# One scan product for both directions in a bidirectional state-space feed-forward, with a new order of its input chunks

**Profile.** How to read it: one execution, slowest core, us unless ns; L and a number is a source line. 1 busy time by engine, 2 the same in 40 slices (tenths; PEclk the granted TensorE clock), 3 DMA queues, 4 the chain that set the end, 5 groups by cost and what they waited for, 6 DMA issues and landing times. The chain is left out here.

```text
span 1900.3 us, 43767 instructions
## 1 busy us (share of the span) xinstructions
PE 1378.7 (73%) x14812; PEld 987.8 (52%) x14886; DVE 1122.9 (59%) x2714; ACT 879.3 (46%) x1861; POOL 820.9 (43%) x924
## 2 busy tenths in 40 slices
PE   3578836989899898998989989757940001999980
PEld 3467624455564555645556455436840001999970
DVE  6478845565756657565575665446863110777764
ACT  2467725454554545444454453225731111776650
POOL 0288813160431605225052160412705775677770
PEclk9699957899999999998999999787555555999995
DMA  4390020000000000000000000020001112444438
GB/s 120 45 156 3 0 101 1 1 2 2 1 2 1 2 1 1 2 1 2 1 2 2 1 2 1 1 105 7 1 0 38 52 54 68 133 137 139 138 101 265
DMA packets 105978, 80.28 MB, mean 42 GB/s; under 512 B 11036, under 2 KB 100648, under 8 KB 105206
## 3 DMA queue, kind: packets, MB, share of 16 engines
q1 hardware_dynamic: 88694, 57.37, 12.5%
q0 software_dynamic: 8704, 16.93, 2.5%
q10 hardware_dynamic: 8448, 4.20, 0.7%
HBM read 33.62 MB, written 31.74 MB: 34 GB/s over the span
## 5 line engine op out<-in xcount | busy, mean ns | idle before, releaser
L1241 POOL TENSOR_TENSOR t_b_sw<-t_b_E,t_b_rZ 128x512 f32<-128x512 f32 x64 | 66.7, 1042 | 398.0 <-DVE t_b_rZ L1064 396.6
L2004 POOL DMA_INDIRECT moe_outs<-t_f_yo,t_f_XR x144 | 173.4, 1204 | 78.2 <-issue 56.6
L1913 PE MATMUL PS<-t_IDB,t_f_XR 128*128 128x128 bf16 x288 | 28.2, 221 | 184.4 <-DMA t_f_XR<-moe_rows 183.7
L1851 POOL DMA_INDIRECT moe_rows<-t_d_XR,t_d_pos x128 | 122.8, 959 | 75.3 <-issue 40.3
L1928 PE MATMUL PS<-t_f_xT,t_d_wall 128*128 128x256 bf16 x432 | 118.8, 275 | 1.9 <-issue 1.8
L1247 POOL TENSOR_TENSOR t_b_swb<-t_b_sw,t_b_swb 128x512 bf16<-128x512 f32 x64 | 73.8, 1153 | 104.3 <-ACT t_b_swb L1326 103.2
L1929 PE MATMUL PS<-t_f_xT,t_d_wall 128*128 128x256 bf16 x432 | 118.4, 274 | 0.0
L1930 PE MATMUL PS<-t_f_xT,t_d_wall 128*128 128x256 bf16 x432 | 118.3, 274 | 0.0
L1913 PEld LDWEIGHTS PS<-t_IDB,t_f_XR 128*128 128x128 bf16 x288 | 19.4, 99 | 185.6 <-DMA t_f_XR<-moe_rows 185.6
L881 PE MATMUL PS<-t_b_sth,t_b_winl 128*128 128x512 bf16 x287 | 108.8, 379 | 0.8
L879 PE MATMUL PS<-t_b_sth,t_b_winh 128*128 128x512 bf16 x287 | 109.0, 380 | 0.1
(11 more groups left out here) (385 smaller groups left out, 4683.5 us busy)
## 6 DMA issues: line engine op xcount, KB each, us to landing
t_f_wt<-t_d_wall SPq DMA_DIRECT2D x72, 192.0 KB
moe_rows<-t_a_fill SPq DMA_DIRECT2D x1, 9360.0 KB, 68.8
t_f_XR<-moe_rows SPq DMA_DIRECT2D x72, 130.0 KB
t_g_y<-moe_outs SPq DMA_DIRECT2D x32, 256.0 KB, 6.0
t_X<-in_x SPq DMA_DIRECT2D x8, 512.0 KB, 7.4
out_x<-t_X ACTq DMA_DIRECT2D x16, 256.0 KB, 6.0
t_d_w<-in_dw SPq DMA_DIRECT2D x1, 3072.0 KB, 14.3
t_b_WinT<-in_bWin SPq DMA_DIRECT2D x1, 2336.0 KB, 8.8
```

The lines of the kernel that those rows point to most:

```text
L1851: pool.indirect_dma_start(XS, bass.IndirectOffsetOnAxis(pos[:, k, b:b + 1], 0), XR[:, r, k, j, :], None).then_inc(s_sc[r], 16)
L2004: pool.indirect_dma_start(YS, bass.IndirectOffsetOnAxis(XR[:, r, j, P:P + 1].bitcast(I32), 0), yo[:, r, j, :], None, bounds_check=2 * C["B ...
```

**Timings so far.**

- time, median of 3 runs: 1899.39 us (1897.98 to 1899.96)
- the profiled execution: 1902.14 us, span 1900.3 us
- TensorE matmul busy: 1378.7 us (73%)
- VectorE busy: 1122.9 us (59%)
- ScalarE busy: 879.3 us (46%)
- GpSimd busy: 820.9 us (43%)
- front softmax product on GpSimd (L1241): 64 of 1042 ns, idle before them 398.0 us
- its low half on GpSimd (L1247): 64 of 1153 ns, idle before them 104.3 us

**Reference program.**

```python
def _hydra(u, in_w, conv_w, conv_b, dt_bias, A_log, Dp, fcD_w, norm_w, out_w):
    zxbcdt = u @ in_w.T
    z, xBC, dt = ...                       # 512, 512 + 64 + 64, 8 + 8 columns
    dt = softplus(dt + dt_bias)            # forward heads, and flipped backward heads
    xBC = silu(conv3(xBC) + conv_b)
    x, Bm, Cm = ...
    # forward and flipped backward scan, in float32:
    #   h = h * exp(dt * -exp(A_log)) + dt * B x ;  y = C h
    y = shift(y_fw) + shift(y_bw)
    y = y + x * repeat(x @ fcD_w.T + Dp, 64)          # skip term
    yg = y * silu(z)
    yg = yg * rsqrt(mean(yg ** 2) + 1e-5) * norm_w
    return yg @ out_w.T
```

**Change tried.** The weights of both directions are added before the product: with `Dec` the decay and `v` the step sizes, W = Dec * (v_fw * CBl + v_bw * CBu + (xd + Dp) on the diagonal). `Dec` is 1 on the diagonal. GpSimd forms the bracket, VectorE multiplies it by `Dec`, and one product with the unscaled, transposed `x` (copied by ScalarE) takes the place of three. The fcD product goes to four column groups of TensorE, whose partial sums a later product with `S8` adds. The order of the input chunks becomes dt, B/C, x, then the gates z, over three PSUM banks instead of four, with bank 0 for the small products. The pairs are staggered, and the points of all engines are placed anew.

```diff
 # TensorE
-for m in range(9): split3(PS[:, m % 4, :], ..., s_z if m < 4 else s_u)   # z, x, B/C; then dt
+dt; chunk(8); chunk(4); chunk(5); chunk(6); cb; chunk(7); chunk(0); chunk(1); xq; chunk(2); xd; chunk(3)
-    last = pe.matmul(PS[0:8, 2, :], fcT[:, k * 8:(k + 1) * 8], cx[:, k, :], start=(k == 0), stop=(k == KC - 1))
+    last = pe.matmul(PS[q:q + 32, 0, :], fcT[:, q:q + 32], cx[:, k, :], start=True, stop=True,
+                     tile_position=(0, q))                    # q = 32 * k
-    last = pe.transpose(PS[:, 2, t * 8:(t + 1) * 8], xdh[:, t * P:(t + 1) * P], IDF[0:8, 0:8])
+    last = pe.matmul(PS[:, 0, t * 8:(t + 1) * 8], xdh[:, t * P:(t + 1) * P], S8[:, :], start=True, stop=True)
-for t in range(NT):
-    seg (UF, UB); transposes of cx; point
-    for c, r: pe.matmul(PS[:, 2 + r, c * G:(c + 1) * G], XX[q, 2, c * P:(c + 1) * P], IDF[q, 64 * r:64 * r + 64], ...)
-    for c, d, r, h2: pe.matmul(o, XX[q, d, h * 64:(h + 1) * 64], Wd[q, h * G:(h + 1) * G], ...)   # Wl, Wu
-    point; point; point
+def ahead(t): seg (UF, UB); transposes of cx
+def scan(t):
+    for c, r, h2: pe.matmul(o, XX[q, t % 2, h * 64:(h + 1) * 64], W[q, t % 2, h * G:(h + 1) * G], start=True, stop=True)
+ahead(0); points(1); ahead(1); points(2); scan(0); points(2); ahead(2); points(2); scan(1); points(2)
+ahead(3); points(2); scan(2); points(2); scan(3); points(3)
 # VectorE
-for i, s in ((2, xd...), (0, v...), (1, v...)):
-    dve.tensor_tensor(XX[:, i, :]..., x3, s.unsqueeze(2).broadcast_to([P, 8, 64]), ALU.mult)
-dve.tensor_tensor(Wl..., Dec..., CBl[:, t, :].unsqueeze(1).broadcast_to([P, 8, G]), ALU.mult)
+def weigh(t):
+    dve.wait_ge(s_Dec, n + 1); dve.wait_ge(s_G, n + 1); wait(dve, s_Y, n - 1)
+    dve.tensor_tensor(W[:, t % 2, :], Dec[:, :], Gm[:, t % GS, :], ALU.mult).then_inc(s_W, 1)
 # GpSimd
-pool.tensor_tensor(Wu..., Dec..., CBu[:, t, :].unsqueeze(1).broadcast_to([P, 8, G]), ALU.mult)
+def spread(dst, per_head, per_col): dst = per_head (broadcast over columns) * per_col (broadcast over heads)
+def scans(n, t):
+    spread(Gm[:, t % GS, :], dv[:, 0, t * 16:t * 16 + 8], CBl[:, t, :])
+    spread(Gt[:, 0, :], dv[:, 0, t * 16 + 8:t * 16 + 16], CBu[:, t, :])
+    pool.drain()
+    pool.tensor_tensor(Gm[:, t % GS, :], Gm[:, t % GS, :], Gt[:, 0, :], ALU.add)
+    pool.drain()
+def skip(n, t):
+    spread(Gt[:, 1, :], xd[:, t * 8:t * 8 + 8], IDM[:, :])
+    pool.drain()
+    pool.tensor_tensor(Gm[:, t % GS, :], Gm[:, t % GS, :], Gt[:, 1, :], ALU.add)
+    pool.drain().then_inc(s_G, 1)
-12 points; ranges(0); point; per pair: Wu; ranges(t + 1); 2 points; low(t - 1); 2 points; low(3)
+6 points; ranges(0); 2; scans(0); 1; ranges(1); 1; scans(1); 1; scans(2); 2; scans(3); 1; skip(0); 1; skip(1); 1
+ranges(2); 1; skip(2); 1; ranges(3); 1; skip(3); 3; low(0); 4; low(1); 3; low(2); 1; low(3)
 # ScalarE, per pair
 act.activation(Dec[:, :], PS[:, 0, :], ACT.Exp).then_inc(s_Dec, 1)
+act.copy(XX[:, t % 2, :], PS[:, 1, :]).then_inc(s_xc, 1)
```

More of the change, by code:

```diff
@@ L688, in _ @@
             def _(dve):
+                for r in range(2):
+                    q = slice(64 * r, 64 * r + 64)
+                    dve.tensor_copy(IDM[q, :], IDF[q, 64 * r:64 * r + 64])
+                dve.tensor_tensor(S8[:, :], IDF[:, 0:8], IDF[:, 32:40], ALU.add)
+                dve.drain()
+                for k in range(2, KC):
+                    dve.tensor_tensor(S8[:, :], S8[:, :], IDF[:, 32 * k:32 * k + 8], ALU.add)
+                    dve.drain()
                 dve.memset(OBP[:, :], 0.0)
@@ L781, in ffn0 @@
         CBu = T("CBu", [P, NT, G])
-        Wl = T("Wl", [P, N])
-        Wu = T("Wu", [P, N])
-        XX = T("XX", [P, 3, N])
+        Gm = T("Gm", [P, GS, N])
+        Gt = T("Gt", [P, 2, N])
+        W = T("W", [P, 2, N])
+        XX = T("XX", [P, 2, N])
         R8 = T("R8", [P, GB])
@@ L898, in back, with chunk @@
                             point()
[L900 to L905, removed]
+                    def chunk(m, s):
+                        split3(PS[:, BANK[m], :], lambda k: winh[:, k, m * P:(m + 1) * P],
                                lambda k: winl[:, k, m * P:(m + 1) * P], lambda k: sth[:, k, :],
-                               lambda k: stl[:, k, :], s_z if m < 4 else s_u, arrive=g * 4 if m == 0 else None)
+                               lambda k: stl[:, k, :], s)
@@ L915, in back @@
                     last.then_inc(s_dt, 1)
                     point()
[L918 to L925, removed]
+                    chunk(8, s_u)
@@ L926, in back @@
+                    chunk(4, s_u)
+                    chunk(5, s_u)
+                    pe.wait_ge(s_c1, g * 5 + 1)
+                    chunk(6, s_u)
+                    pe.wait_ge(s_v, g + 1)
+                    pe.wait_ge(s_cx, g * 5 + 1)
                     pe.sem_inc(s_null, 1)
                     for j in range(GB):
-                        last = pe.matmul(PS[64 * (j % 2):64 * (j % 2) + 64, 3, (j // 2) * G:(j // 2 + 1) * G],
+                        last = pe.matmul(PS[64 * (j % 2):64 * (j % 2) + 64, 0, (j // 2) * G:(j // 2 + 1) * G],
@@ L931, in back @@
                     point()
+                    pe.wait_ge(s_c1, g * 5 + 2)
+                    chunk(7, s_u)
+                    pe.wait_ge(s_c1, g * 5 + 3)
+                    chunk(0, s_z)
+                    pe.wait_ge(s_c1, g * 5 + 4)
+                    chunk(1, s_z)
+                    pe.wait_ge(s_CB, g + 1)
+                    pe.wait_ge(s_cx, g * 5 + 5)
+                    pe.sem_inc(s_null, 1)
+                    for k in range(KC):
+                        q = 32 * k
+                        last = pe.matmul(PS[q:q + 32, 0, :], fcT[:, q:q + 32], cx[:, k, :], start=True, stop=True,
+                                         tile_position=(0, q))
+                    last.then_inc(s_xq, 1)
+                    point()
+                    pe.wait_ge(s_c1, g * 5 + 5)
+                    chunk(2, s_z)
                     pe.wait_ge(s_xs, g + 1)
@@ L935, in back, with ahead @@
                     for t in range(NT):
-                        last = pe.transpose(PS[:, 2, t * 8:(t + 1) * 8], xdh[:, t * P:(t + 1) * P], IDF[0:8, 0:8])
+                        last = pe.matmul(PS[:, 0, t * 8:(t + 1) * 8], xdh[:, t * P:(t + 1) * P], S8[:, :],
+                                         start=True, stop=True)
                     last.then_inc(s_xd, 1)
-                    for t in range(NT):
+                    point()
+                    pe.wait_ge(s_zs, g * 4 + 1)
+                    chunk(3, s_z)
+                    def ahead(t):
                         n = g * NT + t
                         pe.wait_ge(s_Rf, n * 2 + 1)
-                        wait(pe, s_Dec, n)
-                        pe.matmul(PS[:, 0, :], UF[:, :], Rf[:, 0, :], start=True, stop=False)
-                        pe.wait_ge(s_Rf, n * 2 + 2)
-                        pe.matmul(PS[:, 0, :], UB[:, :], Rf[:, 1, :], start=False, stop=True).then_inc(s_seg, 1)
-                        wait(pe, s_XX, n * 3)
-                        pe.wait_ge(s_v, g + 1)
+                        if t == 0:
+                            pe.wait_ge(s_xa, g + 1)
+                        else:
+                            pe.wait_ge(s_Dec, n)
+                        pe.matmul(PS[:, 0, :], UF[:, :], Rf[:, t % 2, 0, :], start=True, stop=False)
+                        pe.wait_ge(s_Rf, n * 2 + 2)
+                        pe.matmul(PS[:, 0, :], UB[:, :], Rf[:, t % 2, 1, :], start=False, stop=True).then_inc(s_seg, 1)
+                        if t == 0:
+                            pe.wait_ge(s_zs, g * 4 + 2)
+                        else:
+                            pe.wait_ge(s_xc, n)
                         for c in range(KC):
@@ L951, in back @@
                         last.then_inc(s_xt, 1)
-                        point()
+                    def scan(t):
+                        n = g * NT + t
                         if t == 0:
-                            pe.wait_ge(s_CB, g + 1)
-                        wait(pe, s_yg, n * 2)
-                        pe.wait_ge(s_XX, n * 3 + 1)
+                            pe.wait_ge(s_zs, g * 4 + 4)
+                        else:
+                            pe.wait_ge(s_yg, n * 2)
+                        pe.wait_ge(s_xc, n + 1)
+                        pe.wait_ge(s_W, n + 1)
+                        pe.sem_inc(s_null, 1)
                         for c in range(KC):
@@ L968, in back @@
[L968 to L980, removed]
+                                for h2 in range(2):
+                                    h = 2 * c + h2
+                                    o = PS[64 * h2:64 * h2 + 64, 2 + r, c * G:(c + 1) * G]
+                                    last = pe.matmul(o, XX[q, t % 2, h * 64:(h + 1) * 64], W[q, t % 2, h * G:(h + 1) * G],
+                                                     start=True, stop=True)
@@ new lines, in scan, with points @@
+                        last.then_inc(s_Y, 1)
+                    def points(k):
```

(228 more changed lines are left out.)

113 lines of the change are left out of this document (43 added, 70 removed).

**After the run.** The edit cost 1.5% of the run time.

The changed kernel takes 1928.72 us (median of 4 runs, 1920.3 to 1933.64) beside 1898.68 us for the kernel before: a ratio of 1.0146, with a 95% interval from 1.0114 to 1.0177. It is slower, by 1.5%. The profiled execution is the fastest of the four, with 1920.3 us and a span of 1918.1 us, so the two profiles differ by 17.8 us of span where the medians differ by 30.0 us.

What follows compares the result with a forecast made beforehand. TensorE was taken to set the pace; an ideal gain of about 13 us a group, less 5 to 6 us waiting for GpSimd and slower VectorE operations, left about 7 us, 56 in all: 1842 us, range 1800 to 1888.

Steps and rivals of the forecast that it cites:

- One scan product saves about 10.7 us a group on TensorE: Scan products on TensorE: one product of about 0.6 us replaces 3.27 us a pair, saving some 2.7 us, 10.7 a group.
- The fcD product on four column groups saves 2.6 us: fcD product on TensorE, busy 4.3 us a group: four column groups side by side save an estimated 2.6 us.
- GpSimd's queue is some 42 us from the C·B product to the last weight: GpSimd: 25 us of weights, 10 of ranges, 7 of next softmax, against 31 to 35 us of TensorE's work.
- TensorE waits 5 to 6 us a group for it: TensorE waits for the next group's softmax products, in GpSimd's same in-order queue: say 5 to 6 us a group.
- Slower VectorE operations beside GpSimd: VectorE operations slow down beside a busy GpSimd and take part in the loss; no separate size given.
- The input stretch costs nothing but what it gains: Stretch ahead of the first decay product: no loss was stated or summed, only the fcD product's 2.6 us gain.
- The strongest way to a slower end: GpSimd delays the next softmax 18 us or more a group; 5 us lost, about 1940 us; slower overall 0.17.
- about 7 us gained: Whole group: net gain of about 7 us after the added waits, 56 us in all.

**Why the prediction was wrong.**

The main cause of the slower time is the work that the change put on GpSimd. It is the engine that also makes the next group's softmax, in program order, and in the scan stretch its queue became longer than TensorE's work. The scan stretch of a group of eight samples is the part from its first decay product to its output product; the input stretch is the part ahead of it. In a steady group TensorE's busy time in the scan stretch fell from 33.3 to 26.3 us, but the stretch took 40.6 us after 40.2 us before. With two of GpSimd's five weight operations a pair left out (the diagonal), the stretch took 33.4 us and the kernel 1863.7 us; with all five left out, 31.2 us and 1844.1 us. The kernel before takes 1898.7 us, the changed one 1928.7 us. So GpSimd's work took back the whole saving, and a second loss, in the input stretch (43.3 to 47.4 us on the average of seven groups), made the kernel slower than it had been.

Point by point:

- *One scan product saves about 10.7 us a group on TensorE.* Somewhat too much. With GpSimd freed of the weights the scan stretch is 8.7 us shorter than before on the average of seven groups (39.9 to 31.2). All of that is busy time (32.6 to 23.4 us), and part of it comes from a granted clock of 1.00 in place of 0.93. The idle time stayed, 7.3 and 7.8 us: the waits for VectorE's weight went, and waits for the next group's front took their place.
- *The fcD product on four column groups saves 2.6 us.* Right for the product, 3.60 us before and 1.07 us now in a steady group; the product that adds the partial sums gives 0.6 us back (0.41 to 1.01 us). The stretch around them lost more than that.
- *GpSimd's queue is some 42 us from the C·B product to the last weight.* Right: 39.4 us, without a pause of more than a quarter of a microsecond.
- *TensorE waits 5 to 6 us a group for it.* This is the first step that failed, by its size: the weights on GpSimd cost the scan stretch 9.3 us in a steady group (40.55 with them, 31.22 without) and 9.1 us on the average of seven. The queue was set against TensorE's work as one sum against another. But a sample's softmax passes the queue twice, with a cast on ScalarE between, and each pass finds other work ahead of it. Of the 9.3 us, 6.4 are idle time of TensorE: five waits for pieces of the next front make 8.55 us with the weights, and three make 2.04 us in the same part without them. The other 2.9 us are the same 281 products, busy 26.3 us in place of 23.4 at a granted clock of 0.92 in place of 1.00. The weights themselves came late too, where no softmax stood in the queue: in the last group, which has no next one, TensorE waited 4.03 us for a weight, and the scan stretch took 29.2 us with the weights on GpSimd and 16.9 us without. Slower VectorE operations beside GpSimd, which the prediction counted in, don't explain what the weights cost: in sum VectorE was busy 65.6 us a group with the weights and 65.8 us without.
- *The input stretch costs nothing but what it gains.* This was not said, it was left out of the sum, and it is the second step that failed, by more than the first: the sum had a gain of 2.6 us there, and the stretch lost 4.1 us on the average of seven groups. In the steady group shown it went from 42.1 to 47.4 us. With dt first, three table loads stand ahead of the first convolution tap on ScalarE. VectorE waits 5.20 us for the tap, its B/C operations take 3.01 us beside GpSimd in place of 1.38, and TensorE waits 4.07 us for the next group's row maximum, with a clock of 0.93 over the stretch in place of 1.00 (0.97 on the average of the seven groups before). The Trainium skill (ScalarE: Activation LUTs, section What ACT_TABLE_LOAD costs) gives 1283 ns for such a load; the trace agrees, with 1.28 us for each of the three. Putting the softplus behind the fourth tap took the 4.07 us wait away, but brought the kernel only to 1911.0 us and the stretch to 46.4 us: a new wait of 2.67 us for the last x chunk came up, whose tanh stood behind a softmax piece of GpSimd. So dt's place explains that one wait; no run brought the stretch back to its old length, and what would stays open.
- *The strongest way to a slower end is GpSimd, with 18 us or more a group.* The direction was right, the size wrong: about 9 us of GpSimd and 4.1 us of the input stretch together do it. That this way's 5 us of loss a group lies near the measured 4.4 us is chance.

In sum, on the average of the seven groups that have a next one: 8.7 us gained by TensorE's shorter scan, 9.1 us given back to GpSimd, 4.1 us lost in the input stretch, 0.4 us lost in the output product and 0.5 us gained in the last products: 4.4 us lost, 118.3 to 122.7 us, where the prediction had about 7 us gained. Over the seven groups that is 30.8 us; the last group regains 9.1 us, 6.4 of them in its scan stretch.

That it is the amount of GpSimd's work, and not one unlucky place in its queue, rests on one other order: with the same operations put in another order the softmax half that had been late came 6 us earlier, a later one cost TensorE 5.95 us, and the kernel took 1920.3 us, 8.4 us less than the changed kernel and still slower than the kernel before. Orders other than these two were not tried.

**What to carry to other kernels.**

An idle engine that serves a pipeline in program order is not free: count what each later piece finds in its queue at the moment it is ready, for the stretch in which the work is placed, and not over the whole group or the span. GpSimd was 43% busy over the span before, and the 9 us that two of the five new operations cost it in the scan stretch made 7.1 us of that stretch. When work is moved earlier, look also at the engines that have to carry it earlier: here two small activations of 0.26 us brought table loads of 1.28 us each ahead of everything that hung on the first tap.

**What the runs showed of the hardware.**

- A VectorE operation on SBUF alone was held by a GpSimd operation for the whole of it. The 128x64 product of VectorE took 0.23 us in the kernel before, with GpSimd idle; at 835.68 in the changed kernel it took 1.03 us and ended at 836.71, where GpSimd's softmax product ran from 835.59 to 836.63. The B/C pair took 1.38 us before and 3.01 us beside GpSimd. The Trainium skill (SBUF — State Buffer, section Terms) says of the port pair that these two engines share that one holds it for its full instruction and the other is blocked meanwhile; the trace agrees, by the end times of those two operations.
- Four float32 products of 512 columns, on four column groups of TensorE, took 1.07 us together, little more than one product of as many columns on the whole array: the first of a pair's two decay products starts at 866.15 and the second at 867.11, 0.96 us later.
- The same output product took TensorE 15.57 us at a granted clock of 1.00 and 18.81 us at 0.83, in two groups of one execution of the kernel before.
- The changed kernel's longer runs had the lower granted clock: spans of 1918.1, 1925.3, 1927.7 and 1931.5 us at mean clocks of 0.855, 0.850, 0.849 and 0.847. Which of the two brings the other these runs don't show.
